# A sum moved in VectorE's queue and a product of ones moved in TensorE's

**Profiler page.** How to read it: one execution, slowest core, us unless ns; L and a number is a source line. 1 busy time by engine, 2 the same in 40 slices (tenths; PEclk the granted TensorE clock), 3 DMA queues, 4 the chain that set the end, 5 groups by cost and what they waited for, 6 DMA issues and landing times. The chain is left out here.

```text
span 758.6 us, 11586 instructions
## 1 busy us (share of the span) xinstructions
PE 646.4 (85%) x3402; PEld 299.7 (40%) x3448; DVE 599.1 (79%) x1062; ACT 488.7 (64%) x740; POOL 387.5 (51%) x493
## 2 busy tenths in 40 slices
PE   0699999937996999879996999846899999999997
PEld 0245555413333433334442444312344444444443
DVE  7888888626784978688776888975999999999874
ACT  5378877704985478637853586114687878878873
POOL 3555676413553146522761277223477677677640
PEclk9899999977998999989998999988999999999999
DMA  6555975138855620444025310001000000000001
GB/s 249 166 155 168 288 206 133 51 123 236 207 167 166 202 77 28 126 152 167 2 83 166 112 55 30 1 8 48 1 15 16 28 14 28 14 14 28 14 15 42
DMA packets 23654, 72.05 MB, mean 95 GB/s; under 512 B 3000, under 2 KB 4024, under 8 KB 22968
## 3 DMA queue, kind: packets, MB, share of 16 engines
q1 hardware_dynamic: 18712, 57.32, 23.9%
q0 software_dynamic: 4896, 14.16, 6.7%
HBM read 62.29 MB, written 9.18 MB: 94 GB/s over the span
## 5 line engine op out<-in xcount | busy, mean ns | idle before, releaser
L1109 PE MATMUL s_ps_gu<-s_xt,gu 128*128 128x512 f16 x352 | 135.7, 386 | 6.1 <-DVE s_ps_gu L1237 3.0
L1110 PE MATMUL s_ps_gu<-s_xt,gu 128*128 128x512 f16 x352 | 135.2, 384 | 0.0
L1237 DVE TENSOR_TENSOR s_ps_gu<-s_ps_gu,gu_ratio 128x1024 f32<-128x1024 f32 x44 | 54.1, 1230 | 30.1 <-PE s_ps_gu L1110 30.1
L998 ACT ACTIVATE s_ps_gu<-s_ps_gu,gu_ratio 128x512 f32<-128x512 f32 x88 | 58.1, 660 | 19.6 <-PE s_ps_gu L1110 19.6
L1150 PE MATMUL s_ps_gu<-down_hi,s_hh 128*128 128x512 bf16 x167 | 65.7, 393 | 3.4 <-DVE resid L1341 2.6
L1151 PE MATMUL s_ps_gu<-down_lo,s_hh 128*128 128x512 bf16 x173 | 67.8, 392 | 0.5
L1152 PE MATMUL s_ps_gu<-down_hi,s_hl 128*128 128x512 bf16 x173 | 67.6, 391 | 0.2
L1786 PE MATMUL s_ps_g<-tern,s_xqt 128*128 128x512 fp8e4 x256 | 65.7, 379 | 1.0 <-ACT s_xqt L1702 0.9
L921 POOL CAST s_hh<-s_h 128x512 bf16<-128x512 f32 x44 | 40.3, 915 | 51.1 <-DVE s_h L1245 51.1
L1786 PE MATMUL s_ps_u<-tern,s_xqt 128*128 128x512 fp8e4 x256 | 65.7, 379 | 0.0
L1109 PEld LDWEIGHTS s_ps_gu<-s_xt,gu 128*128 128x128 bf16 x352 | 34.5, 98 | 72.8 <-ACT s_ps_gu L1003 17.4
(11 more groups left out here) (284 smaller groups left out, 1573.0 us busy)
## 6 DMA issues: line engine op xcount, KB each, us to landing
stage<-staged SPq DMA_DIRECT2D x52, 512.0 KB, 4.0
s_last_slot<-staged SPq DMA_DIRECT2D x12, 512.0 KB, 3.7
tern<-packed SPq DMA_DIRECT2D x11, 512.0 KB
stage<-ctx_t SPq DMA_DIRECT2D x4, 1024.0 KB, 10.0
out<-resid SPq DMA_DIRECT2D x16, 256.0 KB, 2.0
resid<-x SPq DMA_DIRECT2D x3, 1024.0 KB, 12.2
resid<-rows_after_experts POOLq DMA_DIRECT2D x3, 1024.0 KB, 13.2
tern<-packed SPq DMA_DIRECT2D x8, 352.0 KB
```

The costliest lines, as they stand in the source:

```text
L998: act.activation(ps_g[:, f % BANKS, :], ps_g[:, f % BANKS, :], ACT.Copy, scale=core.gu_ratio[:, f, k:k + 1])\
L1109: pe.matmul(bank, core.gu[:, cols], x_hi, start=(k == 0), stop=False, skip_group_check=True)
L1110: return pe.matmul(bank, core.gu[:, cols], x_lo, start=False, stop=True, skip_group_check=True)
L1237: dve.tensor_tensor(ps_gu[:, f % BANKS], ps_gu[:, f % BANKS], ratio, ALU.mult).then_inc(scaled_by_dve, 1)
```

**Timings so far.**

| what | us |
|---|---|
| median of the timed runs | 763.14 |
| the profiled execution, its time | 760.37 |
| the same, its span in the trace | 758.6 |
| TensorE matmul busy (share) | 646.4 (85%) |
| VectorE busy (share) | 599.1 (79%) |
| ScalarE busy (share) | 488.7 (64%) |
| GpSimd busy (share) | 387.5 (51%) |

**Task.**

```python
# step 2, FFN with FP4 weights
gate_up = einsum('bsh,oh->bso', layernorm(x), w_gu)
h = silu(gate) * up
y = einsum('bsi,hi->bsh', h, w_down)              # the down products
x = x + tanh(g_ffn[0]) * y / sqrt(mean(y * y, -1) + 1e-6)
...
# step 4: each of w_gate, w_up, w_down
scale = mean(abs(w)) + 1e-5
wq = clip(round(w / scale), -1, 1)
```

**Modification.**

`all_sums(b)` goes ahead of tile 0's mean square in VectorE's queue. In TensorE's queue the product of ones goes from behind step 6 of tile 1's down product to behind step 8. The product for the lane maximum, which is made in block 0 alone, writes the gate half of bank pair 1 and no longer the half that the product of ones writes.

```diff
-LIMIT_AT = 6
+LIMIT_AT = 8
...
-    ps_limit, ps_lanes = ps_u[:, 1, 0:P], ps_u[:, 1, P:2 * P]
+    ps_limit, ps_lanes = ps_u[:, 1, 0:P], ps_g[:, 1, 0:P]
...
                 largest_of_lanes()
             else:
                 context_exponent(QUANTISED[b][1][0])
+            all_sums(b)
             mean_square(BT * b)
             if b > 0:
                 context_magic(QUANTISED[b][1][0])
...
                 context_scale()
             else:
                 context_rounded(QUANTISED[b][1][0])
-            all_sums(b)
             threshold(b)
             round_piece(b, 0)
             reach(BT * b)
```

**Estimate beforehand.** The prediction took VectorE's chain, from tile 0's mean square on, to set each stretch's end. Savings of 3 x 0.82 + 1.46 + 1.95 = 5.9 us gave 763.1 - 5.9 = 757.2 us, range 754.6 to 759.8.

**Outcome.** Change in run time: -0.95%.

The changed kernel takes 753.48 us (median of 4 runs, 752.96 to 753.51), the kernel before in the same comparison 762.81 us (759.96 to 763.44). The recorded ratio is 0.9905, with a 95% interval of 0.9882 to 0.9927: faster, by 0.7 to 1.2%. It is an estimate of its own and not the quotient of the two medians, which is 0.9878: three of the four runs of the kernel before took 762.5 to 763.4 us, the fourth 759.96 us. The profiled executions have spans of 751.7 and 758.6 us, 6.9 us apart. The change did not touch how much work there is (VectorE busy 600.3 us after, 599.1 before); it moved where engines wait.

What follows compares the result with a forecast made beforehand.

Steps and rivals of the forecast that it cites:

- the 18.5 us: First three blocks' down stretches: TensorE's idle time at the product of ones, behind VectorE's sum; claimed to go without being the gain.
- new stops: TensorE ahead of tile 3's product, waiting for tile 1's finish on VectorE: some 4 us in first block, about 2 in others.
- the sum and the round trip to TensorE: VectorE's sum of the pieces and the wait for TensorE behind it: 0.82 us leaves VectorE's chain in each of three blocks.
- VectorE's wait at tile 1's mean square: Wait for tile 1's late product, claimed to go: 1.46 us in the second block, 1.95 us in the third, none in the first.
- this sum: 3 x 0.82 + 1.46 + 1.95 = 5.9 us off VectorE's chain in three blocks, carried to the kernel's end.
- The way to the slower side: New stop ahead of tile 3 lowers TensorE's clock, delaying last transposes: some 3 us per block, kernel 766 us; slower 0.03.

**Why the prediction was nearly right, and where it was off.**

A stretch here is the time from a block's first transposes to the next block's first wait for VectorE's scaling. In each of three stretches VectorE adds up eight sums of |w|, TensorE multiplies the total with ones, and VectorE makes a threshold of it. The main cause of the faster time: VectorE's chain of work from tile 0's mean square on sets when the stretch ends, and the early sum took waits out of that chain, 0.82 us for the sum and TensorE's product in each block, 1.46 and 1.95 us at tile 1's mean square in blocks 1 and 2, and 0.45 us at its root in the same two. With the sum moved alone, and the product of ones left where it was, the kernel took 753.6 us, as the whole change did (753.5 us), and its three stretches had the changed kernel's lengths to 0.02 us. With 1.7 us more matmuls for TensorE in each stretch the lengths did not move by more than 0.01 us; with one more reduction for VectorE, 1.13 us, each grew by 1.12 to 1.15 us.

- The prediction said that the 18.5 us at which TensorE stood at the product of ones are not the gain. Right. They went to 0, and 12.2 us now stand ahead of down products, 2.6 us before; three of these new stops, 5.06, 1.87 and 1.85 us, are ahead of tile 3's product, where some 4 and about 2 us were estimated.
- The prediction took 0.82 us for the sum and the round trip to TensorE out of VectorE's chain in each block. Right at the threshold (0.82, 0.84, 0.82 us earlier), wrong at the end of the stretch: this is the mis-sized term. The threshold now comes while GpSimd still subtracts, and the 128x1024 comparison behind it took 1.34, 1.16 and 1.15 us instead of 0.75 us. By tile 1's mean square this had cost 0.57 us in block 0 and 0.32 us in each of the others, so block 0 gained 0.23 us for 0.82. With a reduction put between threshold and comparison, the comparison was back at 0.74 us and the stretches shortened by 1.47 us more. The Trainium skill, page "SBUF — State Buffer", section "Who interferes with whom", says that VectorE and GpSimd share a pair of ports, taken by one instruction as a whole, that a `tensor_scalar` in a two-port mode wants it and a `tensor_reduce` never does on this chip. The traces agree on which instruction is held up: the comparison (a `tensor_scalar`) is longer by 0.59 us beside the subtraction, the reduction by 0.01 us. They do not show it held for the whole time: by the trace the subtraction still ran for 0.80 us when the comparison of block 0 began, and the comparison grew by 0.59 us.
- The prediction took off 1.46 us in block 1 and 1.95 us in block 2 for VectorE's wait at tile 1's mean square. Both went, as put, and in block 0 there was none to save. A third wait was missed: behind it VectorE had stood 0.45 us for GpSimd's root in blocks 1 and 2, and that went too.
- The prediction carried this sum to the end of the kernel. The three blocks were forecast at 0.82, 2.28 and 2.77 us and gave 0.23, 2.38 and 3.50 us: 5.9 against 6.1 us. That the total came so near is luck: the slower comparison (1.2 us off), the missed root wait (0.8 us more) and block 2's end (0.64 us more) nearly cancelled. The 0.64 us came behind VectorE's chain, where TensorE itself had been late before: VectorE waited 0.26 us for it at the first scaling and 0.71 us for ScalarE's squares at the next mean square; now it waits 0 and 0.44 us. That was not in the sum.
- The way to the slower side, as the prediction put it, was that TensorE's clock falls at the new stop and holds up the last transposes. In block 0 it did fall: behind the stop of 5.06 us the matmuls start 0.43 us apart instead of 0.215, and the granted clock was 0.50 from 254 to 258 us. Yet the stretch was no longer for it: counted from the stretch's start, VectorE reached its last reduction 0.24 us earlier than before, and the stretch ended 0.23 us earlier. In blocks 1 and 2, behind stops of 1.87 and 1.85 us, the clock stayed at 1.00, where with the old stops of 6.93 and 6.91 us the stretch's mean was 0.91. Where the reduction added on VectorE made these stops 2.99 us, the clock fell there too, and the stretches grew by no more than the reduction. The Trainium skill, page "TensorE: Matmul & The Clock Gate", section "What's actually happening", gives two levels for this clock, 1.2 and 2.4 GHz; an estimate from them for 512 columns, 512 / 1.2 GHz = 0.427 us and 512 / 2.4 GHz = 0.213 us, agrees with the two spacings.
- The predicted time, 757.2 us, was worked from the first median of 763.1 us. The measured 753.5 us lies 1.1 us below the range. The rows of the sum came from an execution of 760.4 us, 2.8 us under that median; taken from it, the same sum gives 754.5 us. The gain by the spans is 6.9 us, 6.1 of it in the stretches; the recorded ratio of 0.9905 makes it 7.2 us; by the medians of that comparison it would be 9.3 us, outside the interval of the ratio. In the comparisons of the later runs, on two chips, the kernel before had medians of 760.5 and 760.9 us, and the early sum alone was 7.3 us faster than the second of them. So of the miss of 3.7 us only 0.2 us is in the stretches and 2.8 us in the starting value; some 0.8 us more lie outside the stretches (0.9 us earlier at the start of the first, 0.1 us lost behind the last), and their cause no run showed.

**What to carry to other kernels.**

The longest idle time in a profile is not the gain to expect: follow both queues on to the next point where they meet, and count what leaves the queue that arrives there last. Count too how much the other queue had to spare: here TensorE had next to none in the kernel before, and its own lateness gave a part of the gain in the third stretch. A small instruction whose input is ready early, but which stands behind long ones in an in-order queue, can hold up another engine; move it into the idle time ahead. Then look at what the shifted instructions now run beside: putting a reduction where GpSimd is busy, and the comparison behind it, was worth 1.5 us more in the three stretches.

**What the runs showed of the hardware.**

- A 128x1024 comparison on VectorE (fp32 to bf16, the first of each stretch) took 0.75 us alone and 1.15 to 1.34 us when a 128x512 subtraction of GpSimd had started first. A VectorE reduction in the same place kept its time (0.69 us).
- A stop of TensorE of 1.9 us left the granted clock at 1.00 (both blocks). Behind a stop of 5.06 us it was 0.50, and the first eleven matmuls started 0.40 to 0.43 us apart. Behind 2.99 us (blocks 1 and 2 of the kernel with the added reduction) it was 0.50 as well. The windows of the changed kernel in block 0 (length, busy us and instructions of each engine, granted clock, DMA share, GB/s):

```profile
250.00:254.00 4.00, 0.00 (x0) 0.00 (x0) 3.85 (x8) 0.00 (x0) 0.56 (x1) 0.81 0.17 67
254.00:258.00 4.00, 3.29 (x8) 1.19 (x9) 3.83 (x6) 1.73 (x3) 1.02 (x1) 0.50 0.75 262
258.00:262.00 4.00, 4.00 (x22) 1.78 (x20) 3.85 (x9) 3.89 (x8) 1.76 (x2) 0.84 0.71 232
```

- In eight traces the first down stretch started at 232.7 to 234.4 us with the same work ahead of it (234.3 and 234.4 us in the two of the kernel before, 232.7 to 233.9 us in the six changed ones), while the length of a stretch repeated to 0.11 us between the two traces of one kernel. A difference under 1 us is better read from a stretch than from the total.
